# More GpSimd score tiles, an earlier bias table and sums on ScalarE's DMA queue in a fused attention and feed-forward kernel

**Profiler page.** How to read it: one execution, slowest core, us unless ns; L and a number is a source line. 1 busy time by engine, 2 the same in 40 slices (tenths; PEclk the granted TensorE clock), 3 DMA queues, 4 the chain that set the end, 5 groups by cost and what they waited for, 6 DMA issues and landing times.

```text
span 393.2 us, 4483 instructions; the slowest of 8 cores (388.2 to 393.2 us)
## 1 busy us (share of the span) xinstructions
PE 310.3 (79%) x1696; PEld 119.1 (30%) x1696; DVE 273.8 (70%) x404; ACT 187.7 (48%) x245; POOL 87.4 (22%) x89
## 2 busy tenths in 40 slices
PE   0398995857788997879639869698998999989970
PEld 0134542321122222212122223123335454454430
DVE  6988534449798776988827766765334878589947
ACT  4484211014445344355536865688733456588121
POOL 6615400000202102138322086034301101000003
PEclk9987999888999999999977997899999999999995
DMA  6800699920000494603960550000000000000004
GB/s 148 212 1 9 153 207 211 202 30 0 0 3 0 101 212 87 237 4 77 200 125 0 175 127 0 1 3 0 2 0 2 0 0 2 0 2 0 0 0 160
DMA packets 11940, 26.49 MB, mean 67 GB/s; under 512 B 6864, under 2 KB 8912, under 8 KB 10896
## 3 DMA queue, kind: packets, MB, share of 16 engines
q1 hardware_dynamic: 11792, 26.20, 28.9%
q10 hardware_dynamic: 128, 0.02, 0.0%
HBM read 24.47 MB, written 1.70 MB: 67 GB/s over the span
## 4 chain that ended last, share of the span: by engine, by line
PE 34%; issue 23%; DVE 21%; ACT 8%; DMA 7%; POOL 4%; SPq 1%; ACTq 1%; DVEq 0%; POOLq 0%
PE ring L821 8%; PE ring L803 8%; DMA bias<-tab 6%; DVE ring L1078 5%; DVE zp L1085 5%; PE acc L734 4%; POOL zp L612 3%; PE ring L719 3%; PE ring L785 3%; ACT zp L916 3%; PE ring L675 2%; DVE qk L420 2%; ACT xn L947 1%; PE ring L702 1%; ACT zp L907 1%
## 5 line engine op out<-in xcount | busy, mean ns | idle before, releaser
L916 ACT ACTIVATE zp<-zp 128x1024 f32<-128x1024 f32 x64 | 66.8, 1053 | 75.6 <-DVE zp L1085 57.4
L1078 DVE CUSTOM_DVE_ANT_1 ring<-ring,bias 128x1024 f32<-128x1024 f32 x64 | 77.1, 1246 | 25.1 <-PE ring L702 19.1
L1085 DVE TENSOR_TENSOR zp<-ring,bias 128x1024 f32<-128x1024 f32 x56 | 67.3, 1216 | 12.1 <-PE ring L719 11.7
L734 PE MATMUL acc<-zp,v 128*64 128x512 f32 x256 | 71.8, 642 | 1.5 <-ACT zp L916 1.5
L719 PE MATMUL ring<-qk 64*128 64x512 f16 x384 | 56.1, 400 | 13.6 <-ACT zp L907 6.2
L612 POOL TENSOR_TENSOR zp<-zp,bias 128x1024 f32<-128x1024 f32 x8 | 18.9, 2360 | 122.4 <-ACT zp L907 122.4
L675 PE MATMUL ring<-xn,room 128*128 128x512 f16 x144 | 35.2, 395 | 5.8 <-DVE qk L1055 2.1
L803 PE MATMUL ring<-xn,room 128*128 128x512 f16 x144 | 31.9, 379 | 0.7 <-DVE xn L411 0.7
L702 PE MATMUL ring<-qk 64*128 64x512 f16 x128 | 20.3, 393 | 13.3 <-DVE cm L1078 5.3
L888 ACT ACTIVATE qk<-ring,qkb 128x1024 f16<-128x1024 f32 x8 | 8.9, 1114 | 44.5 <-PE ring L675 44.5
L719 PEld LDWEIGHTS ring<-qk 64*128 64x128 f16 x384 | 14.8, 97 | 50.4 <-DVE cm L1078 13.4
(11 more groups left out here) (143 smaller groups left out, 403.3 us busy)
## 6 DMA issues: line engine op xcount, KB each, us to landing
bias<-tab SPq DMA_DIRECT2D x16, 952.0 KB, 14.1
room<-L_ffn_W SPq DMA_DIRECT2D x2, 2304.0 KB, 10.0
room<-L_conv_qkv_w SPq DMA_DIRECT2D x1, 1728.0 KB, 12.4
t<-x SPq DMA_DIRECT2D x3, 512.0 KB, 7.5
out<-t SPq DMA_DIRECT2D x6, 256.0 KB, 2.0
qk<-L_conv_proj_w SPq DMA_DIRECT2D x2, 288.0 KB, 9.1
qk<-ct ACTq DMA_DIRECT2D x16, 1.0 KB
sums<-xo SPq DMA_DIRECT2D x14, 2.0 KB, 2.0
```

Source lines behind the costliest of these rows:

```text
L734: last = nc.tensor.matmul(acc[SEAT * hh:SEAT * (hh + 1), f, :], v[:, j, 2 * p + hh, :], zp[:, (u * NT + j) % Z, hh, :], start=j == 0, stop ...
L916: nc.scalar.activation(probs(u, tile), probs(u, tile), ACT.Exp, scale=SCALE).then_inc(S["p_ready"], 1)
L1078: nc.vector.tensor_tensor_reduce(out=image(buf[:, :]), in0=image(buf[:, :]), in1=max_bias(u, hh, i), scale=1.0, scalar=-3.0e38, op0=ALU.ad ...
L1085: nc.vector.tensor_tensor(lines(probs(u, j)), image(buf[:, :], 2), score_bias(u, j), ALU.add)\
```

**Timings so far.**

| what | value |
|---|---|
| time, two runs | 394.3 and 415.61 us (median 404.96) |
| profiled execution | 394.98 us, span of its slowest core 393.2 us |
| span of the 8 cores | 388.2 to 393.2 us |
| busy share of TensorE, VectorE, ScalarE, GpSimd | 79%, 70%, 48%, 22% |
| chain that ended last, by engine | TensorE 34%, issue 23%, VectorE 21%, ScalarE 8%, DMA 7%, GpSimd 4% |

**Task.**

```python
def _L0_conv_ref(x, ...):                       # n = 1024 tokens, 8 heads of 48
    qkv = (tokens @ qkv_w + qkv_b)...            # q, k, v per head
    attn = jnp.einsum('bhnd,bhmd->bhnm', q * scale, k)
    # two-layer MLP over relative coordinates, one value per head and offset
    attn = attn + _relative_bias(h, w, mlp_w1, mlp_b1, mlp_w2, mlp_b2)[None]
    attn = jax.nn.softmax(attn, axis=-1)
    out = jnp.einsum('bhnm,bhmd->bhnd', attn, v)
    ...
    return (out @ proj_w + proj_b)...

def _L0_ffn_ref(x, W1, b1, W2, b2):              # sign weights, absmax-quantised activations
    h = jax.nn.gelu(_bitlinear(x, W1, b1), approximate=False)
    return _bitlinear(h, W2, b2)

x = x + _L0_conv_ref(_ln_c(x), ...)
t = _to_tokens(x)
t = t + _L0_ffn_ref(_ln_t(t), ...)
```

**Change tried.** It does the following. The bias table is multiplied out on TensorE ahead of the means, and VectorE writes it out ahead of the centring. Half of the bias transfers of head pair 0 are issued from ScalarE, and those of pair 1 follow at once. The transfers of the softmax sums are issued by ScalarE in place of SP. The tiles `ct`, `rb`, `gsum` and `lot` go to the second half of `acc`, and all units accumulate in the first half. GpSimd biases 21 score tiles in place of 8, three in each of units 0, 1, 2, 4 and 6 and two in each of units 3, 5 and 7. The exponential of such a tile follows two tiles later as a step `e` of its own, and its product with the values one tile after that.

```diff
 QBUF = PAIRS
-POOL_TILE = 4
+POOL_TILES = [(1, 4, 6)] * 3 + [(1, 3), (1, 4, 6), (1, 3), (1, 4, 6), (1, 4)]
+POOL_LAG = 2
 KEEP = 6
...
+def by_pool(n):
+
+    u, j = divmod(n, NT)
+    return j in POOL_TILES[u]
+
+
 def attention_steps():
...
         for j in range(NT):
+            t = u * NT + j
             out += [("s", u, j)]
-            last = u * NT + j - 2
-            if last >= 0:
-                out += [("pv", *divmod(last, NT))]
+            out += [("e", *divmod(n, NT)) for n in (t - POOL_LAG,) if n >= 0 and by_pool(n)]
+            out += [("e", u, j)] * (not by_pool(t))
+            out += [("pv", *divmod(n, NT)) for n in (t - 2,) if n >= 0 and not by_pool(n)]
+            out += [("pv", *divmod(n, NT)) for n in (t - POOL_LAG - 1,) if n >= 0 and by_pool(n)]
             n = (u + 1) * NT + j + AHEAD
...
-WITHOUT_TILE = ("parts", "lift", "split", "pv", "sums", "sign", "load", "free", "fold", "rsum", "xs", "sq")
+BESIDE_BANK = ("ct", "rb", "gsum", "lot")
+SIDE = RING + 1
+
+WITHOUT_TILE = ("e", "parts", "lift", "split", "pv", "sums", "sign", "load", "free", "fold", "rsum", "xs", "sq")
...
         small = step in (("ot", LAST), ("rb", LAST)) or step[0] in ("mean", "var", "rstd") and step[1] == 1
-        slot = RING + count[1] % 2 if small else count[0] % RING
+        beside = step[0] in BESIDE_BANK and not small
+        slot = RING + count[1] % 2 if small else SIDE if beside else count[0] % RING
         places[step] = (slot, uses[slot])
...
         uses[slot] += 1
-        count[small] += 1
+        if not beside:
+            count[small] += 1
     return places
 PLACE = ring_places()
+POOLED = [(u, j) for u in range(UNITS) for j in POOL_TILES[u]]
+E_AT, PV_AT = ({tuple(at): n for n, at in enumerate(at for kind, *at in STEPS if kind == what)} for what in ("e", "pv"))
...
         eng.wait_ge(free[slot], c + 1)
-        if slot >= RING and c == 0:
-            eng.wait_ge(S["osb_ready"], UNITS - 1 + slot - RING)
+        if slot == RING and c == 0:
+            eng.wait_ge(S["osb_ready"], UNITS)
+        if slot == SIDE and c == 0:
+            eng.wait_ge(S["tab_ready"], 2)
         return tiles[slot], ready[slot]
...
         if n >= Z:
-            eng.wait_ge(S["pv_done"], n - Z + 1)
+            eng.wait_ge(S["pv_done"], PV_AT[divmod(n - Z, NT)] + 1)
...
+
+    def load_bias(eng, p, parts):
+
+        for r in parts:
+            src = bass.AP(tab.tensor, tab.offset + 2 * p * PTS + r * PITCH, [[1, WD], [PTS, 2], [1, ROW]])
+            eng.dma_start(bias[r * WD:(r + 1) * WD, p % 2, :, :], src).then_inc(bias_in[p], 16)
...
     def _(sp):
-        def load_bias(p, parts=range(RT)):
-
-            for r in parts:
-                src = bass.AP(tab.tensor, tab.offset + 2 * p * PTS + r * PITCH, [[1, WD], [PTS, 2], [1, ROW]])
-                sp.dma_start(bias[r * WD:(r + 1) * WD, p % 2, :, :], src).then_inc(bias_in[p], 16)
-
-        def turn_sums(u):
-
-            p, f = unit(u)
-            sp.wait_ge(S["osb_ready"], u + 1)
-            if u > 0:
-                sp.wait_ge(S["rc_ready"], u)
-            for hh in range(2):
-                row = xo[SEAT * hh + D:SEAT * hh + D + 1, p, half(f)]
-                sp.dma_start(sums[:, hh, :], row.rearrange("o (t i) -> o t i", i=HT2)).then_inc(S["sums_in"], 16)
...
             sp.wait_ge(S["tab_out"], 16 * RT)
-            load_bias(0)
+            load_bias(sp, 0, range(RT // 2))
+            load_bias(sp, 1, range(RT))
         for kind, *at in STEPS:
...
                     sp.dma_start(flag[:, :], live_in.to_broadcast([P, 1])).then_inc(S["flag_in"], 16)
-            elif kind == "sums" and at[0] < LAST:
-                turn_sums(*at)
-            elif kind == "qk":
-                if at[1] == 1:
-                    read(sp, ("qk", *at))
-                    load_bias(1, (2 * at[0], 2 * at[0] + 1))
             elif kind == "load":
...
                 read(sp, ("s", *at))
-                load_bias(at[0] // 2 + 2)
+                sp.wait_ge(S["pool_added"], sum(u <= at[0] for u, _ in POOLED))
+                load_bias(sp, at[0] // 2 + 2, range(RT))
         for n, (m, f) in enumerate(OUTS):
...
             p, f = unit(u)
-            pe.wait_ge(S["p_ready"], u * NT + j + 1)
+            pe.wait_ge(S["p_ready"], E_AT[u, j] + 1)
             if j == 0:
...
                     read(pe, ("v", NT // 2 - 1))
-                if u >= 2:
-                    pe.wait_ge(S["osb_ready"], u - 1)
+                if u >= 1:
+                    pe.wait_ge(S["osb_ready"], u)
             for hh in range(2):
-                last = nc.tensor.matmul(acc[SEAT * hh:SEAT * (hh + 1), f, :], v[:, j, 2 * p + hh, :],
-                                        zp[:, (u * NT + j) % Z, hh, :], start=j == 0, stop=j == NT - 1)
+                last = nc.tensor.matmul(acc[SEAT * hh:SEAT * (hh + 1), 0, :], v[:, j, 2 * p + hh, :],
+                                        zp[:, (u * NT + j) % Z, hh, :], start=PV_AT[u, j] == u * NT, stop=PV_AT[u, j] == u * NT + NT - 1)
             last.then_inc(S["pv_done"], 1)
...
         pe.wait_ge(S["consts"], 3)
+        pe.wait_ge(S["mlp2_in"], 16 * (RT + 1))
+        for c in range(TCH):
+            table_chunk(c)
         for f in range(2):
             means(0, f)
-        pe.wait_ge(S["mlp2_in"], 16 * (RT + 1))
-        for c in range(EARLY_CHUNKS):
-            table_chunk(c)
         for f in range(2):
             variances(0, f)
-        for c in range(EARLY_CHUNKS, TCH):
-            table_chunk(c)
         pe.wait_ge(S["masks"], 4)
...
+        def scores_out(u, j):
+            buf, done = filled(act, ("s", u, j))
+            probs_free(act, u, j)
+            nc.scalar.activation(probs(u, j), buf[:, :].rearrange("p (h n) -> p h n", h=2), ACT.Copy).then_inc(done, 1)
+
         def exponentials(u, j):
-            if j == POOL_TILE:
-                buf, done = filled(act, ("s", u, j))
-                probs_free(act, u, j)
-                nc.scalar.activation(probs(u, j), buf[:, :].rearrange("p (h n) -> p h n", h=2), ACT.Copy)\
-                    .then_inc(done, 1)
-                return
-
-            for tile in (POOL_TILE, j) if j == POOL_TILE + 1 else (j,):
-                if tile == POOL_TILE:
-                    act.wait_ge(S["pool_added"], u + 1)
-                else:
-                    read(act, ("s", u, tile))
-                nc.scalar.activation(probs(u, tile), probs(u, tile), ACT.Exp, scale=SCALE).then_inc(S["p_ready"], 1)
+            if j in POOL_TILES[u]:
+                act.wait_ge(S["pool_added"], POOLED.index((u, j)) + 1)
+            else:
+                read(act, ("s", u, j))
+            nc.scalar.activation(probs(u, j), probs(u, j), ACT.Exp, scale=SCALE).then_inc(S["p_ready"], 1)
...
             act.wait_ge(S["pv_done"], (u + 1) * NT)
-            nc.scalar.activation(backwards(xo[:, p, half(f)]), acc[:, f, :], ACT.Copy).then_inc(S["osb_ready"], 1)
+            nc.scalar.activation(backwards(xo[:, p, half(f)]), acc[:, 0, :], ACT.Copy).then_inc(S["osb_ready"], 1)
+            if u < LAST:
+                act.wait_ge(S["osb_ready"], u + 1)
+                if u > 0:
+                    act.wait_ge(S["rc_ready"], u)
+                for hh in range(2):
+                    row = xo[SEAT * hh + D:SEAT * hh + D + 1, p, half(f)]
+                    act.dma_start(sums[:, hh, :], row.rearrange("o (t i) -> o t i", i=HT2)).then_inc(S["sums_in"], 16)
...
         nc.scalar.activation(idh[:, :], ident[:, :], ACT.Copy).then_inc(S["idh_ready"], 1)
-        does = {"qk": qk_high, "ct": maxima_out, "s": exponentials, "sums": products_out,
+        does = {"qk": qk_high, "ct": maxima_out, "s": scores_out, "e": exponentials, "sums": products_out,
                 "sign": take_signs, "lot": lot_out, "f1": first_out, "mean": squares, "var": deviation,
...
                 act.wait_ge(S["late_in"], 48)
-            if kind in does:
+            if kind in does and (kind != "s" or at[1] in POOL_TILES[at[0]]):
                 does[kind](*at)
...
-        for c in (0, 2, 4):
+        for c in (0, 2, 4, 6):
             pre_chunk(dve, nc.vector, c)
...
             channel_sum(0, f)
-        pre_chunk(dve, nc.vector, 6)
+        dve.wait_ge(S["mlp2_in"], 16 * (RT + 1))
+        for r in range(2):
+            table_out(r)
         for f in range(2):
...
         nc.vector.tensor_tensor(qkb[:, :], qkb_in[:, :], qkb_cs[:, :], ALU.add).then_inc(S["qkb_ready"], 1)
-        dve.wait_ge(S["mlp2_in"], 16 * (RT + 1))
-        table_out(0)
-        normalise(0, 0)
-        table_out(1)
-        normalise(0, 1)
+        for f in range(2):
+            normalise(0, f)
         lift(slice(2 * C, 3 * C), 2 * KC)
```

More of the change, by code:

```diff
@@ L174, in tail_steps @@
     return out
-EARLY_CHUNKS = 7
 FIRST = [("mean", 0, 0), ("mean", 0, 1), ("var", 0, 0), ("var", 0, 1), ("rstd", 0, 0), ("rstd", 0, 1)]
@@ L321, in program @@
     acc = es.enter_context(nc.psum_tensor("acc", [P, 2, HALF], F32))
-    tiles = [*ring, *(acc[:, f, :] for f in range(2))]
```

(7 more changed lines are left out.)

**Forecast.** The prediction took the vector engine and TensorE, taking turns with little slack, to bound the opening and attention units. Gains of 11, 6 and 3 us, 20 us in all, off 394.3 us gave 374 us, 8 times in 10 between 362 and 387.

**Outcome.** Slower: a run takes 5.1% more time than it did.

| what | before | after |
|---|---|---|
| median of all runs | 395.24 us | 423.92 us |
| range of all runs | 392.5 to 425.19 us, 10 runs | 414.32 to 437.74 us, 11 runs |
| ratio of undisturbed runs | 1 | 1.0507, 95% interval 1.0474 to 1.054 |
| span of the 8 cores, profiled execution | 388.2 to 393.2 us | 407.6 to 412.3 us |
| busy share TensorE, VectorE, ScalarE, GpSimd | 79%, 70%, 48%, 22% | 76%, 64%, 49%, 29% |

The kernel became 5.1% slower, 20 us. The medians of all runs mix in executions at a lower clock, which the ratio leaves out.

The account below looks back on a forecast made before the run.

Parts of the forecast that it names:

- 11 us from moving the transfers of the softmax sums to ScalarE: Attention units: the sums leave the queue that also carries the bias, saving 7 us of waits and 4 us of clock.
- 6 us from moving 13 score tiles from VectorE to GpSimd: Attention units: thirteen tiles, 15.8 us of vector engine work, move to GpSimd; 6 us counted, as TensorE limits soon after.
- 3 us from the earlier bias table: Opening: bias load starts some 12 us earlier, ending a 5.8 us wait; normalisation 2 to 3 us late, 3 us remain.
- a tile taken from the vector engine pays only until TensorE is the limit: Attention units: TensorE busy 23.40 and vector engine 23.09 of 27 us, neither with much slack; gain counted as 6 us.
- helps here: Attention units: the bank for small products was said to help the move of score tiles to GpSimd; no size given.
- 7 of waits: Attention units: the vector engine waited 9.9 us for the softmax sums, once 6.8 us behind a bias load; 7 us saved.
- 4 of clock: Stretch of the sums wait: TensorE fell to granted clock 0.83, so its 20.05 us busy should shrink; 4 us saved.
- the transfer waits behind the bias load because of its queue: Attention units: the sums shared a queue with the bias, so leaving it should save 7 us of waits.
- GpSimd and ScalarE had the room: Attention units: room for thirteen GpSimd tiles at 2360 ns, 30.7 us, and ScalarE copies of about 14 us.
- the lag of two tiles was enough: Attention units: a lag of two tiles was to cover GpSimd's addition of 2360 ns per tile.
- The strongest way to the other side: Attention units: GpSimd delays, one accumulator and ScalarE's ordered queue cost about 2 us per unit, 16 us; 400 us, slower 0.05.

**Why the prediction was wrong.**

It forecast 374 us, from 362 to 387, as three gains: 11 us from moving the transfers of the softmax sums to ScalarE, 6 us from moving 13 score tiles from VectorE to GpSimd, and 3 us from the earlier bias table. The kernel took 1.0507 times as long as before, about 415 us. None of the three gave its gain.

- **The main cause: more tiles on GpSimd were counted as a gain of 6 us and cost 12.7 us.** In a kernel that otherwise had only the new opening, the 13 added tiles and their order took the ratio from 0.999 to 1.0312. The failed step is "a tile taken from the vector engine pays only until TensorE is the limit", and the 6 us taken from it: it compared sums of busy time, and the step order that all engines share was not followed through. Even by those sums TensorE was already the busier one (23.40 against 23.09 of 27 us), so the 6 us had no working behind them. The products of a GpSimd tile were put one step later than the others', so TensorE, which takes its work in order, does no product in one step and two in another. A pair takes 1.87 us and the next score tile stands behind it; VectorE, with 15.8 us less to add, waited 24 us more for TensorE's tiles (27.3 us for maximum tiles and 26.1 for score tiles, where it was 19.7 and 9.7). With one product per step the same 21 tiles cost 6.2 us in place of 12.7, so the uneven order is about half of this part; that run also moved the sums by one tile and kept the probabilities a step longer, and the even order was not tried with eight tiles. The other 6.2 us stay open: ScalarE's 13 added copies and the ring slots that wait for them are candidates that no run separates. TensorE did not become the limit by its amount of work: of 27 us at full granted clock it was busy 23.40 before and 19.36 after in the changed kernel, while its share of the chain that ended last rose from 34% to 56%. The chain runs over its order.
- **The bank for the small products "helps here" in the prediction; it costs.** The prediction gave it no price. The bank takes the second accumulator. With the 21 tiles in place it added 3.6 us (ratios 1.0312 and 1.0403, sums from SP), and 5 us where ScalarE issued the sums (1.0381 and 1.0507). TensorE waited 10.6 us until ScalarE had emptied the bank of the transposed maxima, and 6.7 us for the accumulator; some 5 of the 10.6 us would have gone by anyway, in one wait for sums that had not landed. The prediction named the single accumulator among what could make the kernel slower, but not that a bank used by four kinds of product makes them wait for each other.
- **The sums on ScalarE's queue were to give 11 us (7 of waits, 4 of clock); they cost 2.7 to 4.1 us.** The step that failed is that the transfer waits behind the bias load because of its queue. In both kernels one pair of these transfers is issued into a running 3.8 MB bias load. Before, from SP; after, from ScalarE (columns: KB each, median us from issue to landing):

```profile
sums<-xo SPq DMA_DIRECT2D x2, 2.0 KB, 14.4
```

```profile
sums<-xo ACTq DMA_DIRECT2D x2, 2.0 KB, 17.4
```

  The 3 us between these two are not the queue's doing but the moment's. In the kernel before the pair was issued 6.5 us after the start of the load, in the changed one 4.1 us after it; with the sums back on SP alone it was again 4.1 us, and the pair took 17.0 us. From ScalarE, but issued 6.1 us into the load (the changed kernel with eight GpSimd tiles), it took 14.5 us. In all eight kernels measured the pair landed within some 0.5 us of the last piece of the load, from either queue. The Trainium skill, "DMA: Bandwidth & Descriptors", section "Issuing engines are not separate DMA queues", states that transfers of all issuing engines run on the same 16 DMA engines and interleave. This case agrees in that the second queue freed nothing (17.4 us from ScalarE, 17.0 from SP); an interleaving that lets 2 KB land ahead of the load is not seen in it. The other side of the move was not counted: ScalarE spends about 1.2 us on issuing the pair in six of the seven units and 1.88 us in one, and its exponentials and copies stand behind that. Sums back on SP alone gave 4.1 us (1.0507 to 1.0403), and without the bank 2.7 us (1.0381 to 1.0312). The clock, counted as 4 us, did not come back either: 0.77 in the stretch from 190 to 220 us where it was 0.83. From 64 to 300 us TensorE was busy 175.9 us at a mean granted clock of 0.89, where it was 191.3 us at 0.93. The pieces named here hold that loss in them; how much of each it is was not separated.
- **The early table was to give 3 us and gave none (ratio 0.999, 0.9972 to 1.0009).** The mechanism was right and the size was not. With the new opening alone the first bias transfer was issued at 25.2 us where it was 40.8, VectorE's first maximum started at 59.36 us where it was 64.14, its 5.8 us of waiting for the bias were gone, and the first unit ended 2 us earlier. The eighth unit of the slowest core ended at 290.5 us where it was 293.9, but what follows took 100.5 us in place of 99.3, so that the span fell by 2.2 us and the time by 0.4 us, which cannot be told from nothing. Why the stage behind took longer stays open.
- **What held:** GpSimd and ScalarE had the room. GpSimd's additions took 2362 ns, ScalarE waited 0.4 us for them in all where it had waited 13.8, and the lag of two tiles was enough. The strongest way to the other side was told as 400 us, and the chance of being slower by over 2% as 5%. That way blamed GpSimd's delays, which did not occur, and the single accumulator and ScalarE's order, which did cost time.

Each part is the difference of two kernels that follow each other, so in this order they add up by construction: opening −0.4 us, tiles 12.7, bank 3.6, sums 4.1, together 20.0 us. The last three are each uncertain by 1.5 to 2 us, so the sizes of bank and sums are the least sure. They are not independent: with the bank, one accumulator and ScalarE's sums in place, taking the 13 tiles back made the kernel 5.5 us slower still (ratio 1.0645), since the first product of each unit then waited 17.4 us for the accumulator to be copied out in place of 6.7.

**What to carry to other kernels.**

In this kernel two engines that hand tiles to each other were both some 86% busy, and moving work off one of them did not pay, as the other's order no longer handed the next tile over in time. For such a pipeline, write down, for two or three tiles, what stands ahead of the next tile in the producer's queue, and keep the secondary work at one piece per tile (worth about 6.5 us here). A buffer taken from a double-buffered accumulator for small products has a price, found by asking what frees it and what stands ahead of that. A small transfer that others wait for gained nothing here from another queue while a large load was in flight, and the engine that issued it paid for it. What could help, and was not tried, is to change the moment of the large load or to avoid the transfer.

**What the runs showed of the hardware that was not expected.**

- A pair of 2 KB transfers issued into a running 3.8 MB load landed when the load did, from either queue: after 17.0 to 17.4 us when issued 4.1 us into it (SP and ScalarE), after 14.4 to 15.4 us when issued 6.1 to 6.7 us into it (SP and ScalarE). Elsewhere such a transfer took about 2.0 us.
- Issuing two such transfers holds ScalarE for about 1.2 us, more than an exponential of 128 by 1024 (1052 ns).
- More additions on GpSimd did not slow those of VectorE: the latter took 1216 ns with 18.9 us of GpSimd's in the kernel and 1219 ns with 49.6 us.
